# Moving the top layers, the last chunks and ScalarE's row fetches in a gather-and-interact kernel on one core

### What does this kernel compute?

```python
h = relu(dense_x @ bw1 + bb1)                       # [2048,13] @ [13,256]
x_bottom = relu(h @ bw2 + bb2)                      # [2048,128]
sparse_embs = emb_tables[arange(26)[None, :], sparse_x]     # [2048,26,128], rows of 512 bytes
combined = concatenate([x_bottom[:, None, :], sparse_embs], axis=1)   # 27 vectors of 128
interactions = einsum('bfd,bgd->bfg', combined, combined)
x_int = interactions[:, rows, cols]                 # the 351 pairs above the diagonal
x_final = concatenate([x_bottom, x_int], axis=-1)
t = relu(x_final @ tw1 + tb1)                       # 128 wide
t = relu(t @ tw2 + tb2)                             # 64 wide
out = sigmoid(t @ tw3 + tb3)                        # [2048,1]
```

### Which lines change?

- One more tile, the last (12) of the last block, is fetched row by row: 92 rows by SyncE and 36 by ScalarE. GpSimd is left with 400 indirect DMAs.
- ScalarE loads 28 addresses at a time, two loads a pair, holds them in registers, and issues 6, 11, 11 and 10, 9, 9 rows between its copies.
- `dots` has two buffers, one for each parity of the pair. Layer 1's part on `dots` runs after the products of the first half of the even block, not before chunk 2; layers 2 and 3 and the probability follow later too.
- The last block has seven transposed chunks and four product chunks. VectorE takes 3 of 4 samples of the first three chunks of the last block's products, and half of the last (it had half of each of five).
- The addresses of the later turns are turned into rows by two queues instead of one.

```diff
-    t_last = [(0, 4), (4, 8), (8, 10), (10, 12), (12, GATHERS)]
-    p_last = [(0, 4), (4, 8), (8, 12), (12, 14), (14, 16)]
+    t_last = [(0, 4), (4, 6), (6, 8), (8, 10), (GATHERS - 1, GATHERS), (10, 11), (11, 12)]
+    p_last = [(0, 4), (4, 8), (8, 12), (12, 16)]
...
-        dots = sb("dots", [P, RUN, PAIR])
+        dots = sb("dots", [P, 2, RUN, PAIR])
...
-            direct_rows(TURNS - 1, 1, "sp_last", True)
+            direct_rows(TURNS - 2, 1, "sp_last", True)
+            direct_rows(TURNS - 1, 2, "sp_end", False, END_SP_LOADS)      # 32, 32, 28 rows
...
-                gather_block(2 * i + 1, 1, True, [k for k in range(GATHERS) if k != DIRECT])
+                fetched = (DIRECT, LAST) if i == PAIRS - 1 else (DIRECT,)
+                gather_block(2 * i + 1, 1, True, [k for k in range(GATHERS) if k not in fetched])
...
 ScalarE, pair(i, half, first)
-                ahead(i, half, 0, first)
-                vectors(2 * i, 0, 1)
-                ahead(i, half, 1, first)
-                vectors(2 * i, 0, 2)
-                ahead(i, half, 2, first)
+                with ExitStack() as held:
+                    at = addresses(held, i, half, 0, first)
+                    fetch(half, at[0:6])
+                    vectors(2 * i, 0, 1)
+                    fetch(half, at[6:17])
+                    vectors(2 * i, 0, 2)
+                    fetch(half, at[17:28])
                 vectors(2 * i, 0, 3)
                 if not first:
-                    probability(i - 1)
                     act.wait_ge(s_prod, NP * (2 * i))
-                ahead(i, half, 3, first)
-                vectors(2 * i + 1, 1, 0)
-                ahead(i, half, 4, first)
-                vectors(2 * i + 1, 1, 1)
-                ahead(i, half, 5, first)
-                vectors(2 * i + 1, 1, 2)
-                ahead(i, half, 6, first)
+                with ExitStack() as held:
+                    at = addresses(held, i, half, 1, first)
+                    vectors(2 * i + 1, 1, 0)
+                    fetch(half, at[0:10])
+                    vectors(2 * i + 1, 1, 1)
+                    if not first:
+                        probability(i - 1)
+                    fetch(half, at[10:19])
+                    vectors(2 * i + 1, 1, 2)
+                    fetch(half, at[19:28])
                 vectors(2 * i + 1, 1, 3)
...
 ScalarE, last_pair(i)
                 for c in range(NT):
                     vectors(2 * i, 0, c)
-                probability(i - 1)
+                    if c < len(END_ACT_LOADS):
+                        ahead(i, 2, c, False, END_ACT_LOADS, END_SP_ROWS)     # 12 rows each
...
 VectorE, pair(i)
                 if not first:
-                    products_kept(2 * i - 1, 1, 1)
+                    products_kept(1 - pd, 2 * i - 1, 1, 1)
+                bottom_relu(i)
+                products_kept(pd, 2 * i, 0, 0)
+                if not first:
                     relu1(i - 1)
-                bottom_relu(i)
+                products_kept(pd, 2 * i, 0, 1)
                 if not first:
                     relu2(i - 1)
-                products_kept(2 * i, 0, 0)
-                products_kept(2 * i, 0, 1)
 VectorE, last_kept(m)
-                for to, at in last_pieces(m, range(QUADS // 2)):
+                for to, at in last_pieces(m, range(2 if m == 3 else 3)):
...
 TensorE, pair(i)
                 transposes(2 * i, 0, 1, i, first)
                 if not first:
-                    layer1(i - 1, second)
+                    layer1_dense(i - 1, second)
                 bottom_layer(i)
                 transposes(2 * i, 0, 2, i, first)
+                products(2 * i, 0, 0, first)
+                if not first:
+                    layer1(i - 1, 1 - pd)
+                transposes(2 * i, 0, 3, i, first)
+                if last:
+                    last_transposes(0)
+                else:
+                    transposes(2 * i + 1, 1, 0, i, False, t_chunks, half, fetched)
+                products(2 * i, 0, 1, first)
                 if not first:
                     layer2(i - 1, second)
-                products(2 * i, 0, 0, first)
-                transposes(2 * i, 0, 3, i, first)
-                if not first:
-                    layer3(i - 1)
-                transposes(2 * i + 1, 1, 0, i, False, t_last if last else t_chunks, half, fetched)
-                products(2 * i, 0, 1, first)
                 if last:
-                    for c in range(1, len(t_last)):
-                        transposes(2 * i + 1, 1, c, i, False, t_last, half, fetched)
-                        last_products(c - 1)
-                    last_products(len(t_last) - 1)
+                    last_transposes(1)
+                    layer3(i - 1)
+                    last_products(0, 0, 0, 4, end=True)
+                    last_transposes(2)
+                    last_products(1, 1, 4, 7)
+                    last_products(2, 1, 7, 8, end=True)
+                    layer1_dense(i, False)
+                    last_transposes(3)
+                    last_products(2, 2, 8, 9)
+                    last_transposes(4)
+                    last_products(3, 2, 9, 12, end=True)
+                    last_transposes(5)
+                    last_products(4, 3, 15, 16)
+                    last_transposes(6)
+                    last_products(5, 3, 12, 13)
+                    last_products(6, 3, 13, 15, end=True)
                 else:
                     hidden_layer(i + 1)
                     transposes(2 * i + 1, 1, 1, i, False)
+                    if not first:
+                        layer3(i - 1)
```

More of the change, by code:

```diff
@@ L19 @@
 ROW_BYTES = 4 * P
-SP_ROWS = 72
-SP_LOAD = 24
-ACT_LOAD = 8
 DIRECT = 0
+SP_ROWS, SP_LOADS = 72, (24, 24, 24)
+ACT_LOADS = (28, 28)
+END_SP_ROWS, END_SP_LOADS = 92, (32, 32, 28)
+END_ACT_LOADS = (12, 12, 12)
 def dlrm_kernel(nc, index, first, square, pair_weights, emb, out):
@@ L72, in dlrm_kernel @@
     assert 2 * wide * QUADS == BLOCK and NT == 4 and p_need == [1, 3]
-    assert all(QUADS * FIELDS * g1 <= P * k1 and g1 - g0 <= per_bank for (_, k1), (g0, g1) in zip(t_last, p_last))
-    TURNS = PAIRS - 1
+    TURNS = PAIRS
     ACT_ROWS = P - SP_ROWS
-    assert SP_ROWS % SP_LOAD == 0 and ACT_ROWS == 7 * ACT_LOAD and PAIRS % 2 == 0
+    assert sum(SP_LOADS) == SP_ROWS and sum(ACT_LOADS) == ACT_ROWS and PAIRS % 2 == 0
+    assert sum(END_SP_LOADS) == END_SP_ROWS and sum(END_ACT_LOADS) == P - END_SP_ROWS
     with ExitStack() as ctx:
@@ L154, in dlrm_kernel @@
         s_direct_at = sem("s_direct_at")
-        s_direct_sp = [sem(f"s_direct_sp{h}") for h in range(2)]
-        s_direct_act = [sem(f"s_direct_act{h}") for h in range(2)]
+        s_direct_more = sem("s_direct_more")
+        s_direct_sp = [sem(f"s_direct_sp{h}") for h in range(3)]
+        s_direct_act = [sem(f"s_direct_act{h}") for h in range(3)]
         s_gather = [[sem(f"s_gather{p}_{k}") for k in range(GATHERS)] for p in range(2)]
@@ L215, in _, with direct_rows @@
             sp.wait_ge(s_direct_byte, 1)
-            with nc.allow_non_contiguous_dma("one column of 128 addresses becomes one row"):
+            with nc.allow_non_contiguous_dma("a column of 128 addresses becomes a row"):
                 sp.dma_start(direct_at[:, 0, :], direct_byte[:, 0:1]).then_inc(s_direct_first, 16)
-                for t in range(1, TURNS):
-                    sp.dma_start(direct_at[:, t, :], direct_byte[:, t:t + 1]).then_inc(s_direct_at, 16)
-            def direct_rows(turn, half, name, reuse):
+            def direct_rows(turn, half, name, reuse=False, loads=SP_LOADS):
                 if reuse:
@@ L225, in direct_rows @@
                     sp.nop(nofuse=True)
-                for r0 in range(0, SP_ROWS, SP_LOAD):
+                r0 = 0
+                for count in loads:
                     with ExitStack() as held:
-                        regs = [held.enter_context(sp.register(f"{name}{half}_{r0 + k}")) for k in range(SP_LOAD)]
-                        sp.load(regs, direct_at[:, bass.ds(turn, 1), r0:r0 + SP_LOAD].rearrange("a t p -> a (t p)"))
-                        for k in range(SP_LOAD):
+                        regs = [held.enter_context(sp.register(f"{name}{half}_{r0 + k}")) for k in range(count)]
+                        sp.load(regs, direct_at[:, bass.ds(turn, 1), r0:r0 + count].rearrange("a t p -> a (t p)"))
+                        for k in range(count):
                             at = sp.snap(regs[k], donate=True, min_val=0, max_val=(FIELDS * VOCAB - 1) * ROW_BYTES)
@@ L234, in direct_rows @@
                                          ).then_inc(s_direct_sp[half], 16)
+                    r0 += count
             sp.wait_ge(s_direct_first, 16)
-            direct_rows(0, 1, "sp_first", False)
-            sp.wait_ge(s_direct_at, 16 * (TURNS - 1))
-            direct_rows(1, 0, "sp_second", False)
+            direct_rows(0, 1, "sp_first")
+            with nc.allow_non_contiguous_dma("columns of 128 addresses become rows"):
```

(137 more changed lines are left out.)

21 lines of the change are left out of this document (11 added, 10 removed).

### Where does the old version spend its time?

The page is one execution under the profiler, slowest core; times in us unless marked ns, Lnnn a source line. Parts: engine busy times, 40 slices in busy tenths (PEclk is TensorE's granted clock), DMA queues, the critical chain, the costliest instruction groups (busy, mean ns, idle before and its releaser), DMA issues.

```text
span 519.9 us, 10622 instructions
## 1 busy us (share of the span) xinstructions
PE 360.9 (69%) x1888; PEld 302.9 (58%) x1888; DVE 283.5 (55%) x1137; ACT 89.2 (17%) x382; POOL 379.5 (73%) x407
## 2 busy tenths in 40 slices
PE   2677877667776666857657776667757667776784
PEld 1465756555665656747556664656647556565663
DVE  5156544657346475554666456474564666446474
ACT  1111111211201121011111111121121111111153
POOL 6777777777777777777777777777777777777760
PEclk9999957768677586877778687685876868676697
DMA  4222222222222222222222222222222222222210
GB/s 113 57 54 59 55 55 58 53 61 54 58 54 54 60 54 59 54 55 59 55 57 55 54 59 55 57 54 55 59 54 56 55 54 59 55 57 54 51 51 1
DMA packets 19514, 29.03 MB, mean 56 GB/s; under 512 B 10703, under 2 KB 12880, under 8 KB 19425
## 3 DMA queue, kind: packets, MB, share of 16 engines
q0 software_dynamic: 12832, 26.31, 20.0%
q1 hardware_dynamic: 4926, 1.62, 1.4%
q10 hardware_dynamic: 1680, 0.43, 0.4%
HBM read 28.31 MB, written 0.01 MB: 54 GB/s over the span
## 4 chain that ended last, share of the span: by engine, by line
ACTq 32%; PE 25%; DVE 14%; issue 13%; ACT 7%; POOL 6%; DMA 2%; POOLq 0%
ACTq L308 28%; DVE dots L420 12%; PE p_wide L513 11%; PE top_bank L547 10%; POOL gathered L265 6%; ACT vecs L284 6%; ACTq L305 4%; PE t_bank L498 2%; PE bottom_bank L478 2%; DMA gathered<-in_emb,rows 2%; DVE dots L427 1%; ACTq L282 0%; PE top_bank L555 0%; ACT prob L297 0%; DVE dots L448 0%
## 5 line engine op out<-in xcount | busy, mean ns | idle before, releaser
L265 POOL DMA_INDIRECT gathered<-in_emb,rows x401 | 378.8, 945 | 124.2 <-issue 116.9
L420 DVE COPY dots<-p_wide 26x56 f32<-26x56 f32 x992 | 242.4, 244 | 153.5 <-PE p_wide L513 140.4
L513 PE MATMUL p_wide<-vecs 128*128 128x104 f32 x992 | 173.7, 346 | 42.9 <-ACT vecs L284 42.9
L513 PEld LDWEIGHTS p_wide<-vecs 128*128 128x128 f32 x992 | 161.6, 255 | 55.8 <-issue 48.9
L284 ACT COPY vecs<-t_bank 128x494 f32<-128x494 f32 (+4 forms) x323 | 76.2, 303 | 420.3 <-PE t_bank L498 271.1
L498 PE MATMUL t_bank<-ident,gathered 128*128 128x128 f32 x401 | 104.1, 358 | 60.7 <-DMA gathered<-in_emb,rows 49.0
L498 PEld LDWEIGHTS t_bank<-ident,gathered 128*128 128x128 f32 x401 | 65.5, 182 | 88.9 <-DMA gathered<-in_emb,rows 66.0
L547 PE MATMUL top_bank<-dots,tw_pair 128*128 128x128 f32 x224 | 50.9, 416 | 46.8 <-DVE dots L420 40.5
L547 PEld LDWEIGHTS top_bank<-dots,tw_pair 128*128 128x128 f32 x224 | 46.2, 313 | 51.9 <-DVE dots L420 44.9
L407 DVE TENSOR_SCALAR top<-top_bank,square_sb 128x128 f32<-128x128 f32 x16 | 5.6, 351 | 52.3 <-PE top_bank L547 52.3
L478 PE MATMUL bottom_bank<-hidden,square_sb 128*128 128x128 f32 x64 | 16.0, 401 | 0.0
(11 more groups left out here) (27 smaller groups left out, 41.0 us busy)
## 6 DMA issues: line engine op xcount, KB each, us to landing
direct<-in_emb SPq DMA_DIRECT2D x1080, 0.5 KB
direct<-in_emb ACTq DMA_DIRECT2D x840, 0.5 KB
gathered<-in_emb,rows POOLq DMA_INDIRECT x401, 2.8
tw_pair<-in_pair_weights SPq DMA_DIRECT2D x1, 448.0 KB, 4.4
direct_at<-direct_byte SPq DMA_DIRECT2D x15, 0.5 KB, 3.7
square_sb<-in_square SPq DMA_DIRECT2D x1, 227.5 KB, 3.0
index_sb<-in_index SPq DMA_DIRECT2D x1, 195.0 KB, 3.1
first_sb<-in_first SPq DMA_DIRECT2D x1, 117.0 KB
```

The lines of the kernel that those rows point to most:

```text
L265: nc.gpsimd.indirect_dma_start(gathered[:, par, k, :], None, table, bass.IndirectOffsetOnAxis(rows[:, b * GATHERS + k:b * GATHERS + k + 1] ...
L420: last = nc.vector.tensor_copy(to, at)
L513: last = nc.tensor.matmul(p_wide[m][:, cols:cols + QUADS * FIELDS], four.rearrange("p j f -> p (j f)"), four[:, :, 1:VECS], start=True, st ...
```

### How fast was the old version?

| | |
|---|---|
| median of 3 runs | 523.53 us |
| the profiled execution's own time | 521.89 us |
| its span in the profile | 519.9 us |
| mean granted TensorE clock | 0.774 |
| GpSimd busy | 379.5 us (73%) |
| TensorE matmul busy | 360.9 us (69%) |
| VectorE busy | 283.5 us (55%) |
| ScalarE busy (without issuing DMAs) | 89.2 us (17%) |
| indirect DMAs of GpSimd | 401 |

### What happened to the run time?

Run time went up by 0.52%.

The changed kernel takes 525.04 us, the median of 20 runs (524.59 to 525.48); the kernel before takes 522.29 us in runs on the same chips (20 runs, 520.83 to 524.94). The ratio is 1.0052, 95% interval 1.0041 to 1.0062: slower by 2.7 us. The profiled executions have spans of 523.1 and 519.9 us, 3.2 us apart.

The account below looks back on a forecast made before the run. GpSimd's gathers set the pace, but VectorE's last copies set the end; these end 1.4 us later, so 523.5 + 1.4 minus a little for possibly shorter stalls gives 524.6 us, range 521.3 to 527.0.

Parts of the forecast that it names:

- GpSimd's gathers set the pace: Whole span: GpSimd's gathers, 0.945 us each with about 0.31 us between, keep the period of 25 at 31.2 us.
- One gather fewer ends GpSimd 1.25 us sooner: End of the gathers: the last ends 1.25 us sooner, but the end hangs on VectorE's copies, eight microseconds later.
- The even block's first products run near 490.5 us: Block 30: later top layers let its first products run at about 490.5 us instead of 494.23.
- The second half of that block waits for ScalarE: Block 30: ScalarE issues 12 rows between copies; chunk 3 copied near 496.5, products done at 499, copies at 503.2 us.
- A gap of about 1.5 us at layer 3: Before the last block's first products: TensorE stands at layer 3 after VectorE's second relu, a gap of about 1.5 us.
- 44 copies for 40 cost 9.1 us for 8.03: Last block: VectorE makes 44 copies in place of 40, nearly all larger, about 9.1 us against 8.03.
- SyncE's 92 extra rows end near 501 us: Behind 464 us: SyncE's 92 rows at 0.40 us each end near 501 us, just in time.
- The sum was 514.1 us: End of VectorE's copies: near 514.1 us, 1.4 us later than before.
- The last layer 1 was to stay as it was: Behind VectorE's last copies: layer 1 to the store stay as they are.

### Why the direction and the range came out right, and more than half of the size was missed

The kernel became slower by 2.7 us (525.04 us against 522.29, ratio 1.0052, interval 1.0041 to 1.0062). The prediction was 524.6 us, some 1.1 us above the kernel before. It gave 0.72 to a change within 0.5% and 0.18 to one slower by more; the result lies just over that edge, and its interval on both sides of it. That 524.6 us is within 0.4 us of the measured time is partly luck: the forecast started from 523.53 us, the median of 3 runs, and the kernel before takes 522.29 us over 20 runs, so a start that was 1.2 us too high made up for most of what the change was undersized by.

**The main cause** is the order of the last pair. The changed TensorE program does layer 3 of the pair before ahead of the last block's first products. Layer 3 needs a relu that VectorE does behind 4.1 us of copies; so TensorE stands for 3.8 us, then its clock is at 1.2 GHz, and VectorE, whose copies are the last to end, has no work for 2.64 us. With layer 3 moved behind those products (and with it two small things, the dense part of the last layer 1 and the previous pair's probability), the gap was gone and the kernel took 523.67 us, ratio 1.0018 in place of 1.0052. That is 1.8 us of the 2.7 by the ratios and 1.4 us by the medians. What makes up the rest is only in part shown.

- *GpSimd's gathers set the pace, so the work on the fifteen earlier pairs moves nothing.* Right. 400 gathers at 0.944 us with the same gap, and a pair still takes 31.2 us, though ScalarE now loads its addresses twice a pair instead of seven times. (The 503 us that the forecast gave the 401 gathers together is 500.9 us, from 3.56 to 504.48 us; its idle time held the wait before the first one. Nothing in the sum hangs on it.)
- *One gather fewer ends GpSimd 1.25 us sooner, but VectorE's copies end the kernel eight microseconds after the last gather.* The second half is right: VectorE's copies end 3.62 us later. The first came as 0.66 us, for the reason in the next point. The gathers are not off the path, either: the chain of waits that ends last runs over them up to the one that starts at 487.89 us, whose tile the even block's first products need.
- *The even block's first products run near 490.5 us and VectorE starts near 492.5 us, 3.8 us sooner than before.* Mis-sized: the products began at 491.36 us and VectorE at 494.98 us, only 1.3 us sooner. Two things were not in the sum. The second buffer of `dots` doubled the zeroing at the start (1.55 us for 0.81), and the first gather started 0.93 us later; near the end a gather was still 0.6 us later than its like before. And TensorE, which no longer had layer 1 to do in front of these products, came to them from waiting for tiles, at a granted clock of 0.50: 3.58 us for 16 matmuls that took 2.03 us before, at 1.00.
- *The second half of that block waits for ScalarE, with its 12 row fetches between copies; its copies begin near 499 us.* The time came out at 499.86 us; the reason was only one of two that ended together. ScalarE was done with its rows at 497.29 us, but the transposes that it copies ended at 497.37 us, because TensorE had the products (to 494.95 us) and layer 1 (to 497.26 us) to finish first. ScalarE's copy began at 497.41 us. In the kernel with layer 3 later and an equal split of the copies TensorE was ready sooner, at 496.94 us, and there it did wait 0.98 us for ScalarE. No run moved layer 1 or the row fetches, so this is read from timelines alone.
- *A gap of about 1.5 us at layer 3.* The mechanism was right and the size was off: 2.64 us. Layer 3 and eight matmuls took 0.38 and 1.11 us in the kernel before, 1.5 us together. Behind the wait they took 0.58 and 2.04 us. With layer 3 moved, the same eight took 1.04 us.
- *44 copies for 40 cost 9.1 us for 8.03.* Right: 9.31 us. What this term costs the whole kernel isn't settled. With layer 3 later and the copies split equally the kernel took 521.62 us, ratio 0.9987, against 1.0018 without the split, but on another chip; by the two profiles it is 0.8 us. The equal split alone made the kernel slower, 528.26 us: by its profile 1.6 us because ScalarE's extra copies held back its copies for TensorE, 1.05 us because the gathers came more slowly, and 0.4 us in the last layer 1.
- *SyncE's 92 extra rows end near 501 us, just in time.* Right: 501.62 us, and nobody waited for them.

The sum was 514.1 us for the end of VectorE's copies. The measured 516.28 us is 0.9 us from their late second half, 1.1 us from the gap and 0.2 us from the copies. The last layer 1 was to stay as it was; it was shorter and took 0.4 us back. With layer 3 later, an equal split and the zeroing of `dots` behind the first row numbers, the kernel took 521.01 us, ratio 0.9972 (0.9951 to 0.9992).

### What carries over to other kernels?

In a drain, the end of a kernel when no new input arrives, the engine that sets the end should not wait for work that a queue's program order has put behind something unrelated. List, for each queue, which wait stands ahead of the first instruction that feeds the engine that sets the end. A wait on the matmul queue can cost twice, once as time and once in the clock of what comes after it: here 3.8 us without work, then 2.04 us for eight matmuls that take 1.04 us at full clock. So size a drain with the durations of the slow clock wherever the change itself makes TensorE wait. Shifting work to a second engine can lose when that engine's other work is on the path: an equal split of the last copies went with 2.9 us more as long as layer 3 stood in the way (1.6 us of it by the split's own doing), and with less, not more, once layer 3 was moved. And compare the forecast change, not the forecast time, with the measured one: a start from 3 runs that was 1.2 us too high hid most of the miss.

### What did the runs show of the hardware that was not expected?

**The pace of GpSimd's gathers isn't quite fixed.** From the first to the last gather an interval took, in the one profiled execution of each kernel, 1.2500 us in the kernel before, 1.2491 in the changed one, 1.2492 with layer 3 later in the last pair, 1.2518 with an equal split of the last block's copies alone, 1.2519 with the zeroing of `dots` later alone, 1.2518 with layer 3 and the zeroing later, 1.2494 with layer 3 later and the equal split, and 1.2491 with all three. Over 399 intervals that is up to 1.1 us, as much as these edits were expected to bring or cost. It is not a gap in the timeline but stands in the gathers' own busy time: 377.5 us in the changed kernel, 378.6 us with the zeroing alone. In that profile it used up the whole 1.08 us of the earlier start, and with the equal split alone it went with last copies that began 1.05 us later. The three slower paces are from one chip and both of the last two from another, but the first chip also gave the 1.2492. What sets the pace was not found.

**Small copies are mostly a fixed cost.** VectorE's copies from PSUM, TensorE's result memory, took 0.25 us with 56 elements a partition and 0.20 us with 28, and before 0.17 us with 14. By the Trainium skill, "VectorE: DVE Perf Modes", section "The TRN2 errata — SBUF-src ops pay a fixed extra latency per instruction", a VectorE copy from PSUM to SBUF costs 120 cycles and, outside its faster modes, one for each element, at 0.96 GHz; an estimate from that page is 0.15 us for 28 elements. This case agrees that the fixed part is the larger one, since twice the elements cost 0.05 us more, and its 0.20 us decides on the size.
